# A four-layer graph network on one core: VectorE's wide comparisons split into four of 128 columns, and the first layer's message products into four scalar products

## Chip, cores and metric

The kernel runs on one core of a Trainium2 chip. The metric is the device time of one execution in microseconds. Three executions of the kernel before took 3895.04 to 3897.06 us, with a median of 3895.39 us.

## What is computed

The input is `x`, 3125 nodes by 128 features, and 53125 edges sorted by destination. Four layers follow one another; each takes `h = relu(layernorm(x))` and adds its result to `x`. Cut to what matters:

```
# layer 0: attention with one head
e   = leaky_relu((h@W2.T@a_s)[dst] + (h@W1.T@a_t)[src]);  p = exp(e - segment_max(e, dst)[dst])
out = segment_sum((h@W1.T)[src] * (p / segment_sum(p, dst)[dst])[:, None], dst)
# layer 1: relational sum          relu(h@root + segment_sum(proj[src, rel_type], dst) + bias)
# layer 2: two graph convolutions  segment_sum(h'[src] * norm[:, None], dst), each with a norm over the graph
# layer 3: two attention convolutions with four heads of 32 features
alpha = einsum(q[dst], k[src] + e) / sqrt(32);  p = exp(alpha - segment_max(alpha, dst)[dst])
out   = segment_sum((v[src] + e) * (p / segment_sum(p, dst)[dst]), dst) + h@Ws + bs
```

Every layer thus gathers one row for each edge by `src`, multiplies it in the attention layers, and sums the rows of all edges with the same `dst`.

## The kernel before, in words

The program is written in Bass: each engine has its own instruction list, and semaphores tie the lists together. There is no scheduler; the order on an engine is the order of the code.

Edges lie in tiles of 128, one edge on each partition. Four tiles make a group (`TPG = 4`), eight groups a chunk (`GPC = 8`), and there are 13 chunks, so 104 groups (`NG`). Six passes run over all 104 groups, in this order: attention pass `att0` (layer 0), the linear passes `lin0` (layer 1), `lin1` and `lin2` (layer 2), and the attention passes `att1` and `att2` (layer 3).

In every pass GpSimd (POOL) gathers the rows of a group by four indirect DMAs of 128 rows, one for each tile, with the row numbers of a tile in one column of `srcI` or `relI` in SBUF (line 455 for attention, line 469 for the linear passes). A segment sum is a matmul on TensorE: the gathered rows or messages of a tile times a one-hot matrix of 128 edges by 128 nodes, which says to which node of the tile's window each edge belongs. Four such products of a group are added up in a PSUM bank of 512 columns (`NU`), and VectorE adds the bank to `numS` at the group's base.

VectorE builds these one-hots. `iota_j` is a 128 x 128 tile in which each row holds 0 to 127, and `dstP[:, T]` holds in column t the window position of the node of each edge of tile t. Before the change one `tensor_tensor` makes the four one-hots of a group: 128 x 512 results, both inputs in SBUF and both spread over the missing axis (`tt`, the helper of line 706, is `dve.tensor_tensor`; all its calls stand in the profile under L706, and are told apart by their tiles).

```
tt(Sb[:, s % SBN], iota_j[:].unsqueeze(1).broadcast_to([P, TPG, P]),
   dstP[:, TPG * s:TPG * s + TPG].unsqueeze(2).broadcast_to([P, TPG, P]),
   ALU.is_equal).then_inc(S["s_ready"], 1)
```

In the linear passes `onehots(k)` writes them into `Sl`, a part of the tile `gathered_rows`, eight groups deep and four groups ahead of use; step k of VectorE's loop is `onehots(k + 4)`, a wait for TensorE's product of group k (`rows_used`), and the addition into `numS`. GpSimd runs ahead by up to nine groups (`LRING`).

In the attention passes step s of VectorE's loop is, in order: `head_sums(s - 1)` (layer 3 only), `add_sums(s - 13)` (two additions of 512 columns, the second on 3 or 8 partitions only, `extra_sums_transposed`), `products(s)` (layer 3 only: query times gathered key), one step of the chunk's softmax for some s, `messages(s - 11)`, and one more step of the softmax. `messages` (line 901) multiplies the gathered values by the edges' factors from `pe8` (128 x 512, both inputs in SBUF), then builds the one-hots in `Sb`. In the softmax, `below_maxima` (lines 955 to 972) ends with three small instructions on one partition: L967, L970 and L972. GpSimd may gather for group s once `messages` has passed group s - 24 (att0) or s - 15 (att1, att2) (`msg_ready`, line 453).

TensorE waits for `s_ready` ahead of the segment sums of a group. `node_sums` (line 1292) in the attention passes and `linear` (line 1319) use the one-hots.

Of the kernel before, what the change touches and what calls it, by code (L numbers as in the profile page):

```python
# [31 lines left out]
def gnn_stack_kernel(nc, A, out):  # L32
# [8 lines left out]
    ALU, ACT, AX = mybir.AluOpType, mybir.ActivationFunctionType, mybir.AxisListType  # L41
# [4 lines left out]
    P = 128  # L46
    TPG, GPC = 4, 8
# [15 lines left out]
    SBN = 3  # L63
# [17 lines left out]
    with ctx:  # L81
# [616 lines left out]
        def _(dve):  # L698
            d = Tally(S["dve"])
# [5 lines left out]
            def tt(o, x, y, op):  # L705
                return dve.tensor_tensor(o, x, y, op)  # L706
# [63 lines left out]
            then(tt(R0[:, 130:131], R0[:, 128:129], R0[:, 129:130], ALU.add))  # L770
            dve.tensor_scalar(R0[:, 131:132], R0[:, 130:131], 0.2, None, ALU.mult).then_inc(S["r0_ready"], 1)

            def row_stats(b):
                dve.bn_stats(stats[:, b, :], xN[:, b, :])

# [83 lines left out]
            def attention(a):  # L859
# [41 lines left out]
                def messages(s):  # L901
                    g = s % GPC
                    v = rows_of(a, s)[:, :, a["v0"]:a["v0"] + D].rearrange("p t (h d) -> p t h d", h=H)
                    f = pe8[:, s // GPC % 2, 0:H, TPG * g:TPG * g + TPG].rearrange("p h t -> p t h").unsqueeze(3).broadcast_to([P, TPG, H, D // H])
                    tt(msg[:, s % 2].rearrange("p t (h d) -> p t h d", h=H), v, f, ALU.mult).then_inc(S["msg_ready"], 1)
                    tt(Sb[:, s % SBN], iota_j[:].unsqueeze(1).broadcast_to([P, TPG, P]),
                       dstP[:, TPG * s:TPG * s + TPG].unsqueeze(2).broadcast_to([P, TPG, P]),
                       ALU.is_equal).then_inc(S["s_ready"], 1)

                def self_scores(c):  # L910
                    return QXf[c % 2][:, 0:4 * TPC].rearrange("p (t w) -> p t w", w=4)
# [97 lines left out]
            def linear(p):  # L1009

                for slot in range(NSLOT):
                    dve.wait_ge(S[f"tstored{slot}"], TOTAL[1 + p["k"]][slot])
                if p["k"] == 0:
                    dve.wait_ge(S["zeroed"], 2)

                held = {}

                def onehots(k):

                    K = NG * p["k"] + k  # L1020
                    if k >= GPC:
                        dve.wait_ge(S["rows_used"], K - GPC + 1)
                    tt(Sl[:, k % GPC], iota_j[:].unsqueeze(1).broadcast_to([P, TPG, P]),
                       dstP[:, TPG * k:TPG * k + TPG].unsqueeze(2).broadcast_to([P, TPG, P]),
                       ALU.is_equal).then_inc(S["s_ready"], 1)

                for k in range(AHEAD):
                    onehots(k)
                for k in range(NG):
                    K = NG * p["k"] + k  # L1030
                    if k + AHEAD < NG:
                        onehots(k + AHEAD)
                    if p["k"] == 0 and k % GPC == 0:
                        c = k // GPC
                        dve.wait_ge(S["deg_sqrt"], 14)
                        piece = dinvT[:, c * (NP // NCH):(c + 1) * (NP // NCH)]
                        dve.reciprocal(piece, piece)
                    if k % 4 == 0:
                        held["base"] = load_values(dve, span_baseI[0:1, k:k + 4], f"lin_span_{K}", 4, N)
                    dve.wait_ge(S["rows_used"], K + 1)  # L1040
                    if k:
                        dve.wait_ge(S["lin_used"], K)
                    w = ds(held["base"][k % 4], SPAN)
                    tt(numS[:, w], numS[:, w], NU[k % 2][:], ALU.add).then_inc(S["lin_used"], 1)
                dve.wait_ge(S["lin_used"], NG * (p["k"] + 1))
# [364 lines left out]
```

## Time and profile before

| | |
|---|---|
| median of three executions | 3895.39 us |
| the profiled execution, its own time | 3898.94 us |
| its span, first to last instruction | 3897.1 us |
| GpSimd busy | 2592.9 us, 67% |
| TensorE busy | 2374.4 us, 61% |
| VectorE busy | 1865.3 us, 48%, 3953 instructions |
| ScalarE busy | 587.8 us, 15% |
| granted TensorE clock, mean | 0.697 |
| DMA, mean | 92 GB/s |

The span is what the sum of the prediction is made in; the execution's own time lies 1.84 us over it. A gather is an instruction of GpSimd named DMA_INDIRECT; its time in the profile is that of issuing it on GpSimd, and the rows land later. In the chain of waits "issue" is time in which the engine waited for nothing that the profile shows. Durations of one engine overlap: the next VectorE instruction begins before the one ahead of it has ended, so that the distance of two starts is what an instruction costs in a queue, not its duration.

### The profile page before, as it was taken

How to read it: one execution, taken by the hardware profiler on the slowest of the kernel's cores; microseconds unless marked ns; L12 is line 12 of the kernel's file. 1: busy time of each engine (PE TensorE's matmuls, PEld its weight loads, DVE VectorE, ACT ScalarE, POOL GpSimd, SP SyncE). 2: the span in 40 equal slices, each digit the busy share in tenths (PEclk: the TensorE clock that was granted, in tenths of full speed). 3: DMA queues.
4: the chain of work that ended last, by engine and by line, in shares of the span. 5: the costliest groups of instructions: out<-in, count | busy, mean ns of one | idle time of the engine just before them, and what ended most of it. 6: DMA issues, size and time to landing. Idle time of an engine off the chain costs nothing.

```text
span 3897.1 us, 43873 instructions
## 1 busy us (share of the span) xinstructions
PE 2374.4 (61%) x12256; PEld 1801.0 (46%) x12460; DVE 1865.3 (48%) x3953; ACT 587.8 (15%) x1289; POOL 2592.9 (67%) x2561
## 2 busy tenths in 40 slices
PE   1577766774444464444454444457777776777777
PEld 1455555533333343333333333335656654566665
DVE  4255555633223242222232222236777784777777
ACT  1322222030000020000010000132222202222220
POOL 0477777327777737777747777537777745777773
PEclk9988887885555565555555555567888987888887
DMA  3333333132222212222212222146666626666661
GB/s 75 78 71 73 73 74 69 28 145 53 53 53 53 53 37 53 53 53 53 53 50 53 53 53 53 39 144 173 171 169 169 165 61 183 167 168 171 167 168 35
DMA packets 345055, 356.71 MB, mean 92 GB/s; under 512 B 125614, under 2 KB 267637, under 8 KB 344821
## 3 DMA queue, kind: packets, MB, share of 16 engines
q0 software_dynamic: 93184, 219.12, 21.3%
q1 hardware_dynamic: 245494, 132.86, 13.3%
q10 hardware_dynamic: 6148, 1.93, 0.3%
q8 instruction: 114, 1.87, 0.2%
q14 instruction: 115, 0.94, 0.1%
HBM read 323.81 MB, written 30.05 MB: 91 GB/s over the span
## 4 chain that ended last, share of the span: by engine, by line
POOL 63%; issue 20%; PE 7%; DVE 4%; DMA 4%; SPq 1%; ACT 1%; DVEq 0%; POOLq 0%; ACTq 0%
POOL gathered_rows L455 33%; POOL gathered_rows L469 30%; PE QX L1142 4%; DMA gathered_rows<-key_value_rows,src_index 2%; PE NU L1142 1%; PE MTB L1142 1%; DVE messages L706 1%; SPq L341 0%; DMA open_tiles<-end_ahead_penalty 0%; DVE x_rows L706 0%; PE MID L1180 0%; PE MTB L1180 0%; DVE query_key_products L706 0%; ACT h_transposed L582 0%; DVE extra_sums_transposed L706 0%
## 5 line engine op out<-in xcount | busy, mean ns | idle before, releaser
L1142 PE MATMUL NU<-gathered_rows 128*128 128x128 f32 x2496 | 635.9, 436 | 810.3 <-DMA gathered_rows<-gcn_rows,src_index 539.7
L455 POOL DMA_INDIRECT gathered_rows<-key_value_rows,src_index x832 | 887.3, 1066 | 318.1 <-issue 247.1
L469 POOL DMA_INDIRECT gathered_rows<-gcn_rows,src_index x832 | 786.8, 946 | 346.9 <-issue 252.9
L1142 PEld LDWEIGHTS NU<-gathered_rows 128*128 128x128 f32 x2496 | 553.5, 326 | 992.9 <-issue 985.3
L706 DVE TENSOR_TENSOR sums_transposed<-sums_transposed,NU 128x512 f32 x624 | 425.9, 682 | 1168.2 <-PE NU L1142 1165.1
L455 POOL DMA_INDIRECT gathered_rows<-gat_rows,src_index x416 | 465.7, 1119 | 250.5 <-issue 126.5
L469 POOL DMA_INDIRECT gathered_rows<-relation_rows,src_relation_index x416 | 393.4, 946 | 148.4 <-issue 126.5
L1142 PEld LDWEIGHTS NU<-edge_node_onehot,messages 128*128 128x128 f32 x2496 | 388.3, 222 | 18.2
L1142 PE MATMUL NU<-edge_node_onehot,messages 128*128 128x128 f32 x2496 | 385.7, 306 | 12.2 <-issue 4.3
L1142 PE MATMUL MTB<-edge_node_onehot,edge_factors 128*8 128x128 f32 (+1 forms) x2496 | 350.8, 287 | 0.0
L1142 PEld LDWEIGHTS MTB<-edge_node_onehot,edge_factors 128*8 128x8 f32 (+1 forms) x2496 | 235.4, 94 | 96.5 <-issue 15.4
L618 ACT ACTIVATE window_distance<-dst_in_window_row,minus_partition 128x512 bf16<-128x512 bf16 x312 | 225.1, 722 | 333.1 <-PE QX L1142 307.5
L706 DVE TENSOR_TENSOR query_key_products<-QX,gathered_rows 128x512 f32<-128x512 f32 x208 | 142.1, 683 | 274.9 <-DMA gathered_rows<-key_value_rows,src_index 239.8
L1142 PE MATMUL QX<-query_window,node_edge_onehot 128*128 128x132 f32 (+1 forms) x1248 | 200.9, 303 | 111.6 <-DMA query_window<-query_rows 72.6
L1142 PE MATMUL NU<-start_penalty,zero_weights 128*128 128x512 bf16 x420 | 239.4, 570 | 8.5 <-DVE edge_node_onehot L706 8.3
L1142 PEld LDWEIGHTS QX<-query_window,node_edge_onehot 128*128 128x128 f32 x1248 | 175.0, 215 | 141.0 <-issue 124.1
L706 DVE TENSOR_TENSOR extra_sums_transposed<-extra_sums_transposed,MTB 8x512 f32 (+1 forms) x312 | 209.4, 671 | 55.5 <-PE MTB L1142 55.4
L1142 PE MATMUL QX<-query_window,relation_weights 128*128 128x132 f32 x832 | 164.1, 359 | 87.6 <-issue 34.5
L706 DVE TENSOR_TENSOR gathered_rows<-iota_window,dst_in_window_by_edge 128x512 f32<-128x512 f32 x312 | 212.6, 685 | 6.3 <-DMA relation_rows<-gathered_rows 6.3
L706 DVE TENSOR_TENSOR edge_node_onehot<-iota_window,dst_in_window_by_edge 128x512 f32<-128x512 f32 x312 | 211.2, 677 | 0.0
L706 DVE TENSOR_TENSOR messages<-gathered_rows,edge_factors 128x512 f32<-128x512 f32 x312 | 211.0, 676 | 0.0
L1142 PEld LDWEIGHTS QX<-query_window,relation_weights 128*128 128x128 f32 x832 | 141.9, 255 | 110.2 <-issue 94.2
(250 smaller groups left out, 2228.2 us busy)
## 6 DMA issues: line engine op xcount, KB each, us to landing
query_window<-query_rows SPq DMA_DIRECT2D x832, 66.0 KB
dst_in_window_row<-dst_in_window SPq DMA_DIRECT2D x156, 256.0 KB
gathered_rows<-gcn_rows,src_index POOLq DMA_INDIRECT x832, 2.5
gathered_rows<-key_value_rows,src_index POOLq DMA_INDIRECT x832
relation_rows<-gathered_rows SPq DMA_DIRECT2D x25, 512.0 KB, 2.6
gathered_rows<-gat_rows,src_index POOLq DMA_INDIRECT x416, 2.6
query_window<-gat_target_scores SPq DMA_DIRECT2D x416, 2.0 KB
gathered_rows<-relation_rows,src_relation_index POOLq DMA_INDIRECT x416, 2.5
```

The lines of the kernel that those rows point to most:

```text
L455: pool.indirect_dma_start(out=rows_of(a, s)[:, t, :], out_offset=None, in_=a["table"], in_offset=bass.IndirectOffsetOnAxis(ap=srcI[:, TPG ...
L469: pool.indirect_dma_start(out=lrows[:, TPG * (K % LRING) + t, :], out_offset=None, in_=p["table"], in_offset=bass.IndirectOffsetOnAxis(ap= ...
L618: own.step(act.activation(STa[:, s % 2, :], drow_sb[:, half, q:q + TPG * P], ACT.Square, bias=neg_iota_p[:]))
L706: return dve.tensor_tensor(o, x, y, op)
L1142: return pe.matmul(o, l, r, start=start, stop=stop)
```

## The change

The wide comparison becomes four comparisons of 128 columns, one for each tile. Each has one tensor input, `iota_j` without any spreading, and compares it with a scalar for each partition, one column of `dstP`. The semaphore is raised by the last of the four. It holds in all six passes. In att0 alone, where there is one head, the product of gathered values and factors becomes four products of 128 columns with a scalar for each partition. The messages of att1 and att2 stay as they are. On VectorE, 624 instructions of 512 columns become 2496 of 128, and 104 more become 416. Nothing changes on the other engines, in the data, in the buffers or in the number of semaphore counts.

```
+            def edge_onehots(to, s):
+                for t in range(TPG):
+                    last = dve.tensor_scalar(to[:, t, :], iota_j[:], dstP[:, TPG * s + t:TPG * s + t + 1], None, ALU.is_equal)
+                last.then_inc(S["s_ready"], 1)
...
                 def messages(s):
...
-                    tt(msg[:, s % 2].rearrange("p t (h d) -> p t h d", h=H), v, f, ALU.mult).then_inc(S["msg_ready"], 1)
-                    tt(Sb[:, s % SBN], iota_j[:].unsqueeze(1).broadcast_to([P, TPG, P]),
-                       dstP[:, TPG * s:TPG * s + TPG].unsqueeze(2).broadcast_to([P, TPG, P]),
-                       ALU.is_equal).then_inc(S["s_ready"], 1)
+                    if L3:
+                        last = tt(msg[:, s % 2].rearrange("p t (h d) -> p t h d", h=H), v, f, ALU.mult)
+                    else:
+                        for t in range(TPG):
+                            last = dve.tensor_scalar(msg[:, s % 2, t, :], v[:, t, 0, :],
+                                                     pe8[:, s // GPC % 2, 0, TPG * g + t:TPG * g + t + 1], None, ALU.mult)
+                    last.then_inc(S["msg_ready"], 1)
+                    edge_onehots(Sb[:, s % SBN], s)
...
                 def onehots(k):
...
-                    tt(Sl[:, k % GPC], iota_j[:].unsqueeze(1).broadcast_to([P, TPG, P]),
-                       dstP[:, TPG * k:TPG * k + TPG].unsqueeze(2).broadcast_to([P, TPG, P]),
-                       ALU.is_equal).then_inc(S["s_ready"], 1)
+                    edge_onehots(Sl[:, k % GPC], k)
```

## Rows read from the trace of the kernel before

**Rows 1.** The chain of waits that ended last: shares by engine.

```profile
POOL 63%; issue 20%; PE 7%; DVE 4%; DMA 4%; SPq 1%; ACT 1%; DVEq 0%; POOLq 0%; ACTq 0%
```

**Rows 2.** Stretches: busy PE, PEld, DVE, ACT, POOL, clock, DMA share; att0, att1, att2's tail.

```profile
133.00:726.00 593.00, 409.13 (x2628) 322.69 (x2674) 290.36 (x646) 144.66 (x245) 465.69 (x416) 0.82 0.36 73
2600.00:3153.00 553.00, 410.29 (x2584) 332.62 (x2630) 400.86 (x808) 147.82 (x339) 429.98 (x404) 0.85 0.62 170
3815.00:3870.00 55.00, 42.52 (x284) 31.58 (x287) 42.52 (x91) 0.70 (x4) 7.69 (x12) 0.82 0.02 6
```

**Rows 3.** Costliest groups of instructions: count, busy us, mean ns, idle before.

```profile
L455 POOL DMA_INDIRECT gathered_rows<-key_value_rows,src_index x832 | 887.3, 1066 | 318.1 <-issue 247.1
L469 POOL DMA_INDIRECT gathered_rows<-gcn_rows,src_index x832 | 786.8, 946 | 346.9 <-issue 252.9
...
L455 POOL DMA_INDIRECT gathered_rows<-gat_rows,src_index x416 | 465.7, 1119 | 250.5 <-issue 126.5
...
L706 DVE TENSOR_TENSOR gathered_rows<-iota_window,dst_in_window_by_edge 128x512 f32<-128x512 f32 x312 | 212.6, 685 | 6.3 <-DMA relation_rows<-gathered_rows 6.3
```

**Rows 4.** Timeline of att2: start us, us, instruction. A gather under two wide instructions.

```profile
3321.97 0.67 DVE L706 TENSOR_TENSOR extra_sums_transposed<-extra_sums_transposed,MTB 8x512 f32 x1
...
3323.17 0.67 DVE L706 TENSOR_TENSOR messages<-gathered_rows,edge_factors 128x512 f32<-128x512 f32 x1
3323.23 2.04 POOL L455 DMA_INDIRECT gathered_rows<-key_value_rows,src_index  x1 [0.30 <-issue]
...
3323.77 0.67 DVE L706 TENSOR_TENSOR edge_node_onehot<-iota_window,dst_in_window_by_edge 128x512 f32<-128x512 f32 x1
```

**Rows 5.** Timeline of att2: the same pair behind a pause of VectorE.

```profile
3409.19 0.69 DVE L706 TENSOR_TENSOR query_key_products<-QX,gathered_rows 128x512 f32<-128x512 f32 x1 [3.36 <-DMA gathered_rows<-key_value_rows,src_index]
3409.80 0.68 DVE L706 TENSOR_TENSOR messages<-gathered_rows,edge_factors 128x512 f32<-128x512 f32 x1
3409.92 1.38 POOL L455 DMA_INDIRECT gathered_rows<-key_value_rows,src_index  x1 [0.30 <-issue]
3410.39 0.69 DVE L706 TENSOR_TENSOR edge_node_onehot<-iota_window,dst_in_window_by_edge 128x512 f32<-128x512 f32 x1
```

**Rows 6.** Single instructions by line (min/median/max ns): a comparison with a scalar; a PSUM source.

```profile
L713 DVE TENSOR_SCALAR identity<-iota_window,gcn_small x1: 278/278/278, 9.7 to 9.7; 128x128 f32<-128x128 f32 x1
L817 DVE TENSOR_SCALAR gathered_rows<-QX,inverse_root_degree x12: 350/351/351, 1965.5 to 1979.9; 128x128 f32<-128x128 f32 x12
```

**Rows 7.** Timeline of the setup: eight scalar products in a row, and the next instruction.

```profile
67.38 1.53 DVE L762 TENSOR_SCALAR relation_weights<-query_key_products,relation_coefficients 128x128 f32<-128x128 f32 x8
68.95 0.35 DVE L764 SCALAR_TENSOR_TENSOR relation_weights<-query_key_products,relation_coefficients,relation_weights 128x128 f32<-128x128 f32 x1
```

**Rows 8.** Timeline of att0: a gather under three small instructions and two wide ones.

```profile
508.86 0.27 DVE L967 TENSOR_SCALAR max_change_by_feature<-max_change,chunk_continues 1x128 f32<-1x128 f32 x1
508.94 2.45 POOL L455 DMA_INDIRECT gathered_rows<-gat_rows,src_index  x1 [0.30 <-issue]
509.06 0.21 DVE L970 TENSOR_SCALAR max_change_by_gat_extra<-max_change,chunk_continues 1x2 f32<-1x2 f32 x1
509.19 0.15 DVE L972 COPY tile_last_max<-tile_forward_max 1x4 f32<-1x4 f32 x1
509.26 0.67 DVE L706 TENSOR_TENSOR messages<-gathered_rows,edge_factors 128x512 f32<-128x512 f32 x1
509.87 0.67 DVE L706 TENSOR_TENSOR edge_node_onehot<-iota_window,dst_in_window_by_edge 128x512 f32<-128x512 f32 x1
```

**Rows 9.** Timeline of att0: L967 in the middle of a gather.

```profile
279.10 0.94 POOL L455 DMA_INDIRECT gathered_rows<-gat_rows,src_index  x1 [0.31 <-issue]
...
279.57 0.52 DVE L967 TENSOR_SCALAR max_change_by_feature<-max_change,chunk_continues 1x128 f32<-1x128 f32 x1
```

**Rows 10.** Timeline of the linear passes: a gather and the one-hots over it, twice.

```profile
1036.74 0.94 POOL L469 DMA_INDIRECT gathered_rows<-relation_rows,src_relation_index  x1 [0.30 <-issue]
1037.27 0.68 DVE L706 TENSOR_TENSOR gathered_rows<-iota_window,dst_in_window_by_edge 128x512 f32<-128x512 f32 x1
...
1602.77 0.95 POOL L469 DMA_INDIRECT gathered_rows<-gcn_rows,src_index  x1 [0.30 <-issue]
1603.14 0.68 DVE L706 TENSOR_TENSOR gathered_rows<-iota_window,dst_in_window_by_edge 128x512 f32<-128x512 f32 x1
```

## Prediction, made before the changed kernel ran

> **What bounds the kernel now.** I read the chain of waits first: GpSimd holds 63% of it and its "issue" gaps 20% [rows 1]. The two together are the six passes in which it gathers. TensorE and VectorE run beside it: in att1 VectorE is busy 401 of 553 us and TensorE 410 [rows 2]. So VectorE's own speed is not what counts. What counts is what VectorE does to the gathers.
>
> The groups show that it does something. A gather takes 0.946 us in lin1 and lin2 but 1.066 in att1 and att2 and 1.119 in att0 [rows 3]. Over that floor, 832 x 0.120 = 100 us and 416 x 0.173 = 72 us are lost, nearly all of it in some 290 gathers. The timeline shows where: a gather that starts 0.06 us behind a message product takes 2.04 us, and ends 0.83 us after the end of the one-hots behind that product [rows 4]. Since 0.94 - 0.82 = 0.12, I read it so: GpSimd reads the row numbers from SBUF 0.12 us after its start, and cannot while a VectorE instruction with two SBUF inputs runs. An instruction that starts later costs nothing: in the linear passes one-hots start 0.37 to 0.53 us behind the gather, which takes 0.94 all the same [rows 10].
>
> When GpSimd waits, does it get in between two such instructions? On one timeline it does not [rows 4]; on the other it does [rows 5], since the gather ends 0.82 us after the end of the product (3410.48) and not of the one-hots. I went through all 140 gathers caught under a message product with one-hots right behind: 101 go as in [rows 4], and there the product always takes 0.67 us; 39 go as in [rows 5], and there it takes 0.68. The 0.67 us form always has, since VectorE's last pause, an instruction on few partitions ahead of it (here the addition on 8, each step has one); the other form does not. I call the first kind of queue closed, the second open.
>
> **The change, part by part.** *Price on VectorE.* A comparison with a scalar took 278 ns, the same kind of instruction with a PSUM source 351 [rows 6]; the difference, 73 ns, is about 62 columns at the wide instruction's rate (0.60 us for 512), and says that from SBUF to SBUF it handles two columns at a time. Eight in a row start 1.57 / 8 = 0.196 us apart [rows 7], so four cost 0.784 us against about 0.60 for the wide one (the two starts in [rows 4]): 0.18 us more for each set, 0.37 more in att0 where messages are split as well. VectorE has that room: 401 / 553 = 73% becomes 76% in att1. In the linear passes it idles most of each group. TensorE gets its one-hots four groups ahead there. So VectorE's 624 x 0.18 + 104 x 0.18 = 131 us are priced at nothing, with 3 us for the three tails of 13 groups behind the last gather, in which TensorE and VectorE work alone (42.5 of 55 us each in att2) [rows 2]; the whole of VectorE's extra there would be 9 us. Should that cover go, in a step of the softmax that waits for VectorE, messages would be late next, and GpSimd has a slack of 3 groups.
>
> *Price on GpSimd.* The small instructions of the softmax are of the new kind. One gather starts 0.08 us behind L967 [rows 8]; it ends at 511.39, 0.85 us after the end of the one-hots at 510.54. GpSimd lost three handoffs between small instructions and wide ones, although these three move 128, 2 and 4 columns only. I found eleven places where such a row caught a reading, and it lost in all of them. So an instruction of the new kind also keeps GpSimd out, and a row of them in a closed queue is one closed stretch. They also have a second meeting. L967 starts 0.47 us after a gather does, and takes 0.52 in place of 0.27 [rows 9]: it is held until GpSimd lets go at about 0.72. There GpSimd does something, writing I assume, that wide instructions with two inputs never disturbed. If the new kind is there first, the writing should wait for it. No row shows this; I bound it by nothing from below (a gather loses nothing) and by the rest of the row of instructions from above, and take the reading's behaviour, as the nearest.
>
> att0: a closed stretch is 1.27 us long now (0.60 + 0.67) and becomes 7 x 0.196 + 0.28 = 1.65. The gather's period is 0.946 + 0.30 = 1.25. Now only the reading can be caught, and by up to 1.10 us (less 0.17: start ahead of the gather and reading point): a random start costs 1.10^2 / 2.5 = 0.48 us, measured 72 / 104 = 0.69. After: a start from -0.05 to 0.45 catches the writing (mean 1.23 us, share 0.40), one from 0.45 to 0.72 is itself held and catches the next reading (0.87, 0.22), one after 0.72 catches it too (1.24, 0.38): 1.15 us. The rise is 0.67 against the model, 0.46 against the measured; I take 0.56 x 104 x 0.85 for closed queues = **+50 us**; bounds -60 and +70.
>
> att1 and att2: only the second half is split, so a stretch ends 1.47 - 1.27 = 0.20 us later. Closed queues, 60% there: 0.20 x 208 x 0.6 = +25. In open ones GpSimd slips in between, and the one-hots' own share of today, about 16 us by the end of the wait, falls to 4: -12. Together **+13 us**; bounds -50 and +42.
>
> Linear passes: queues are open, since each addition waits 3.7 us for TensorE on 128 partitions. The first comparison starts where the one-hots start now, and the phase is locked: 280 of 312 start 0.37 to 0.56 us after a gather does, 133 of these before 0.45. These may come ahead of the writing and hold it for the rest of one instruction, about 0.07 us: 312 x 0.48 x 0.07 = **+10 us**; bounds 0 and, if all four hold, 312 x 0.48 x 0.66 = +99.
>
> Sum: 50 + 13 + 10 + 3 = +76 us on 3898.9, so 3975; the median of the runs stands 3.6 us under the profiled execution, which gives 3971.
>
> **The rivals.** *A, faster: GpSimd slips in between any two short instructions.* Then splitting is a cure. Two meetings for each 1.25 us of a row, each waiting 0.1 us on average (half of 0.196): att0 keeps 1.57 x 1.6 x 0.1 x 104 = 26 of 72 us; att1 and att2 keep the message products (0.13 us a group) and 0.125 for comparisons, 53 of 100; with +10 and +3 the sum is -80 and the time 3816. For it: open queues with wide instructions [rows 5], and a gap of 0.13 us between the columns of two scalar instructions. Against it: [rows 8], eleven of eleven. It decides where GpSimd wins over half of the handoffs in closed queues. The Trainium skill, page "SBUF — State Buffer", section "Who interferes with whom", says that the shared pair is held for a whole instruction by whichever of VectorE or GpSimd came first, while the other blocks; by that alone GpSimd would enter at each end, which is this rival's time.
>
> *B, slower still: short instructions shut it out in open queues too.* Then the linear passes pay 99 instead of 10, att1 and att2 42 instead of 13, att0 58 + 3: 3895.4 + 202 = 4097. For it: nothing measured is open and of the new kind. Against: open queues let GpSimd in at 0.08 us of overlap, and the scalar form overlaps its successor as little. The same page of the Trainium skill, section "SBUF: two separate sides", warns that GpSimd cannot write its descriptors under a two-port VectorE instruction; it speaks against this change, and its strongest form is this rival.
>
> *C: the comparison does not run at two columns.* Then it takes no second port, needs about 0.26 us, and nearly all losses but those of layer 3's products go: about -142, 3755. The comparison's 278 ns speak against it [rows 6].
>
> **How the numbers follow.** The forecast (lost handoffs in closed queues only) has 0.50, A 0.28, B 0.17, C 0.03, and 0.02 is left for effects that cancel. A measurement can tell about 0.2%, 8 us. The forecast's own range is 3925 to 4040: linear 0 to +30, att0 +20 to +70, att1 and att2 -10 to +42; 0.02 of it and 0.02 of the rest fall within 0.2%. Faster 0.31, no change 0.04, slower 0.65. The range from 3800 to 4060 holds the forecast and A, and leaves out B and C.
>
> **What would show it.** Right: gathers of att0 at about 1.24 us mean (1.119 + 50 / 416), of att1 and att2 near 1.08, of the linear passes 0.95; comparisons 0.196 us apart; single gathers over 2.5 us under eight scalar instructions; comparisons of 0.5 us where GpSimd was first. Wrong: att0 gathers under 1.05 us (rival A); linear gathers at 1.0 or more (rival B); comparisons of 0.35 us (rival C); VectorE in place of GpSimd in the chain.

## The result and the profile after

The changed kernel takes 3792.16 us (median of 8 runs, 3779.20 to 3796.43) beside 3893.42 us of the kernel before (8 runs): the ratio is 0.9737, 95% interval 0.9724 to 0.9751. The change makes the kernel 2.6% faster, some 101 us. I had forecast 3971 us, slower, with a range from 3800 to 4060.

The profiled execution of after took 3781.85 us, with a span of 3779.7 us. That is 117.4 us under the span of before; the executions themselves spread by 17 us, so 101 us is the effect, and 117 us is what two single traces differ by.

First the page of after: the busy times of the engines, the shares of the chain of waits, and the groups that answer to [rows 3] (count, then busy us, mean ns, idle before).

```profile
PE 2348.6 (62%) x12256; PEld 1785.5 (47%) x12460; DVE 2012.1 (53%) x6137; ACT 588.2 (16%) x1289; POOL 2476.3 (66%) x2561
...
POOL 57%; issue 20%; PE 11%; DVE 7%; DMA 4%; SPq 1%; ACT 1%; DVEq 0%; ACTq 0%; POOLq 0%
...
L455 POOL DMA_INDIRECT gathered_rows<-key_value_rows,src_index x832 | 826.3, 993 | 311.8 <-issue 253.2
L469 POOL DMA_INDIRECT gathered_rows<-gcn_rows,src_index x832 | 787.3, 946 | 347.4 <-issue 253.0
L455 POOL DMA_INDIRECT gathered_rows<-gat_rows,src_index x416 | 409.3, 984 | 249.5 <-issue 124.4
```

GpSimd is still the bound, with 57% of the chain in place of 63% [rows 1]. VectorE now works 147 us more and 2184 instructions more, and none of it shows in the time: the gathers' gain below is the whole difference, so this price lies hidden, as forecast. The gain lies in the gathers. Those of att0 went from 1.119 to 0.984 us [rows 3], 465.7 - 409.3 = 56 us. Those of att1 and att2 went from 1.066 to 0.993, 887.3 - 826.3 = 61 us. In the linear passes nothing moved (946 ns both times). 56 + 61 = 117 us is the whole difference of the spans.

The timeline of after (start us, us, instruction) shows how. First att0, where VectorE ran from the addition on 3 partitions into its row of eight short instructions:

```profile
326.74 0.68 DVE L706 TENSOR_TENSOR extra_sums_transposed<-extra_sums_transposed,MTB 3x512 f32 x1 [0.37 <-PE MTB L1150]
327.03 1.28 POOL L455 DMA_INDIRECT gathered_rows<-gat_rows,src_index  x1 [0.30 <-issue]
327.35 1.01 DVE L915 TENSOR_SCALAR messages<-gathered_rows,edge_factors 128x128 f32<-128x128 f32 x4
328.13 0.94 DVE L776 TENSOR_SCALAR edge_node_onehot<-iota_window,dst_in_window_by_edge 128x128 f32<-128x128 f32 x4
```

The queue is closed in the prediction's sense, and the gather should have waited to the end of the comparisons. It ends at 328.31; by the 0.82 us that it needs from its reading on, it read at 327.49: 0.07 us after the end of the addition (327.42), while the first scalar product had begun. GpSimd won the first handoff. In att2 the same happens at the border of a wide product and the comparisons:

```profile
3387.43 0.67 DVE L706 TENSOR_TENSOR query_key_products<-QX,gathered_rows 128x512 f32<-128x512 f32 x1
3388.03 0.67 DVE L706 TENSOR_TENSOR messages<-gathered_rows,edge_factors 128x512 f32<-128x512 f32 x1
...
3388.37 1.16 POOL L455 DMA_INDIRECT gathered_rows<-key_value_rows,src_index  x1 [0.30 <-issue]
3388.63 0.94 DVE L776 TENSOR_SCALAR edge_node_onehot<-iota_window,dst_in_window_by_edge 128x128 f32<-128x128 f32 x4
```

The product's 0.67 us says that the queue is closed; the gather ends at 3389.53, 0.83 us after the end of the product (3388.70), not of the comparisons as in [rows 4]. But there are still rows in which GpSimd loses several handoffs, behind the softmax's small instructions:

```profile
559.21 0.41 DVE L977 TENSOR_SCALAR max_change_by_feature<-max_change,chunk_continues 1x128 f32<-1x128 f32 x1
559.41 0.22 DVE L980 TENSOR_SCALAR max_change_by_gat_extra<-max_change,chunk_continues 1x2 f32<-1x2 f32 x1
559.54 0.15 DVE L982 COPY tile_last_max<-tile_forward_max 1x4 f32<-1x4 f32 x1
559.61 0.85 DVE L915 TENSOR_SCALAR messages<-gathered_rows,edge_factors 128x128 f32<-128x128 f32 x4
559.88 2.06 POOL L455 DMA_INDIRECT gathered_rows<-gat_rows,src_index  x1 [0.30 <-issue]
560.39 0.86 DVE L776 TENSOR_SCALAR edge_node_onehot<-iota_window,dst_in_window_by_edge 128x128 f32<-128x128 f32 x4
```

To compare kernels I counted in each trace the gathers that came more than 0.03 us late, and those of them that were passed over: at least one VectorE instruction ended in their wait and another went ahead of GpSimd. The table has them for the kernels below too; the times in its last column are medians, and each kernel's ratio to the kernel before stands with its experiment. The counts of gathers passed over are good to some seven in att1 and att2, since a few instructions end within hundredths of a microsecond of the reading.

| kernel | att0: gather ns, late / passed over | att1, att2: gather ns, late / passed over | us |
|---|---|---|---|
| before | 1119, 91 / 70 | 1066, 192 / 79 | 3893.4 |
| after | 984, 60 / 13 | 993, 148 / 34 | 3792.2 |
| comparisons_only | 1044, 69 / 44 | 1002, 169 / 38 | 3813.1 |
| tensor_tensor_128 | 1251, 88 / 81 | 1067, 153 / 75 | 3966.1 |
| immediate_scalars | 1104, 81 / 78 | 1045, 137 / 72 | 3860.9 |
| pause_between | 1044, 81 / 39 | 1000, 166 / 13 | 3807.5 |
| sum_on_128 | 1001, 74 / 9 | 1050, 170 / 66 | 3832.4 |
| immediate_and_sum_on_128 | 982, 31 / 21 | 1034, 133 / 61 | 3812.6 |
| before_all_pauses | 989, 79 / 1 | 1003, 174 / 7 | 3788.1 |
| changed_all_pauses | 958, 58 / 6 | 978, 115 / 0 | 3768.7 |

### The profile page after: what moved, and what is told of

Its sections match the earlier page's. It is cut to its first block, busy times and chain, and to the rows that moved or that the text cites. A ratio compares the mean times of both kernels' runs of the same rounds, so it can differ in the third digit from the quotient of the medians.

```text
span 3779.7 us, 46057 instructions
## 1 busy us (share of the span) xinstructions
PE 2348.6 (62%) x12256; PEld 1785.5 (47%) x12460; DVE 2012.1 (53%) x6137; ACT 588.2 (16%) x1289; POOL 2476.3 (66%) x2561
## 4 chain that ended last, share of the span: by engine, by line
POOL 57%; issue 20%; PE 11%; DVE 7%; DMA 4%; SPq 1%; ACT 1%; DVEq 0%; ACTq 0%; POOLq 0%
POOL gathered_rows L469 31%; POOL gathered_rows L455 25%; PE QX L1150 5%; PE NU L1150 2%; DMA gathered_rows<-key_value_rows,src_index 2%; PE MTB L1150 2%; DVE edge_node_onehot L776 1%; DVE messages L706 1%; DVE query_key_products L706 1%; DVE extra_sums_transposed L706 1%; DVE sums_transposed L706 1%; PE MID L1150 1%; DMA open_tiles<-end_ahead_penalty 0%; SPq L341 0%; DMA gathered_rows<-gat_rows,src_index 0%
## 5 line engine op out<-in xcount | busy, mean ns | idle before, releaser
L455 POOL DMA_INDIRECT gathered_rows<-key_value_rows,src_index x832 | 826.3, 993 | 311.8 <-issue 253.2
L455 POOL DMA_INDIRECT gathered_rows<-gat_rows,src_index x416 | 409.3, 984 | 249.5 <-issue 124.4
L776 DVE TENSOR_SCALAR gathered_rows<-iota_window,dst_in_window_by_edge 128x128 f32<-128x128 f32 x1248 | 280.9, 320 | 6.1 <-DMA relation_rows<-gathered_rows 6.1
L776 DVE TENSOR_SCALAR edge_node_onehot<-iota_window,dst_in_window_by_edge 128x128 f32<-128x128 f32 x1248 | 279.7, 287 | 0.0
```

Of the source, the lines that this page charges most:

```text
L455: pool.indirect_dma_start(out=rows_of(a, s)[:, t, :], out_offset=None, in_=a["table"], in_offset=bass.IndirectOffsetOnAxis(ap=srcI[:, TPG ...
L776: last = dve.tensor_scalar(to[:, t, :], iota_j[:], dstP[:, TPG * s + t:TPG * s + t + 1], None, ALU.is_equal)
```

## Experiments

The question of all of them: who wins the handoff at the end of a VectorE instruction in a closed queue, GpSimd or the next instruction, and is it the length of the next one, its form, or what ran before that decides? Each ratio is to the kernel before as it was timed again beside that run (its median lay between 3882 and 3893 us), so kernels are best compared by their ratios.

### The parts of the change

`comparisons_only` is the changed kernel with the first layer's message product wide again:

```
-                    if L3:
-                        last = tt(msg[:, s % 2]..., v, f, ALU.mult)
-                    else:
-                        for t in range(TPG): ...
+                    last = tt(msg[:, s % 2]..., v, f, ALU.mult)
```

> The changed kernel with the message products of att0 wide again; the comparisons stay split in all passes. Theory 1 (GpSimd gets in at the end of every short instruction, so what a gather can lose is one instruction's length): a wide product of 0.67 us is back in 104 groups, gathers of att0 go from 984 ns to about 1030 (half of them back to the product's own share), +20 us on the changed kernel, near 3812. Theory 2 (the form with one tensor input is what matters, length does not): the same sign, but the product is then the only offender, also near 3812. Theory 3 (my forecast: queues behind an instruction on few partitions stay closed): the product and the four comparisons behind it are one closed stretch of 1.47 us, att0 gathers at 1150 ns or more, over 3860.

Measured: 3813.06 us, ratio 0.9802 (0.9776 to 0.9828). The comparisons alone bring (1 - 0.9802) x 3893 = 77 us of the 101, the scalar products the rest; this is what the first two theories expected and not the third, which was my forecast's. In att0 the gathers passed over rise from 13 to 44: in 35 of these the handoff lost is that between the addition on 3 partitions and the wide product. This is the handoff that the scalar products win back.

`linear_only` is the kernel before with only the comparisons of the linear passes split:

```
-                    tt(Sl[:, k % GPC], iota_j[:]..., dstP[:, TPG * k:TPG * k + TPG]..., ALU.is_equal).then_inc(S["s_ready"], 1)
+                    edge_onehots(Sl[:, k % GPC], k)
```

> The kernel before with the comparisons split in the three linear passes alone. Theories 1 and 2: nothing to gain there, since the gathers of the linear passes are at 946 ns already, and nothing to lose if a short instruction never holds a gather's writing: 3893, within 3 us. Rival B of the prediction and my forecast's linear term: +10 to +99 us, gathers at 954 ns or more.

Measured: 3888.29 us, ratio 1.0004 (0.9994 to 1.0014). The linear passes neither pay nor gain.

### Is it the length or the form?

`tensor_tensor_128` keeps the count and size of the short instructions, but each has two tensor inputs, the second a column spread over 128:

```
-                    last = dve.tensor_scalar(to[:, t, :], iota_j[:], dstP[:, TPG * s + t:TPG * s + t + 1], None, ALU.is_equal)
+                    last = tt(to[:, t, :], iota_j[:], dstP[:, TPG * s + t:TPG * s + t + 1].broadcast_to([P, P]), ALU.is_equal)
```

> The changed kernel with the same split, but each short instruction is again a tensor_tensor of 128 columns with two inputs in SBUF (the scalar column spread over the 128). Theory 1 (length): as fast as the changed kernel within 10 us, 3785 to 3800, gathers of att0 near 990 ns. Theory 2 (the one-input form): four of them in a row block like the wide one, att0 gathers near 1110 and those of att1 and att2 near 1060 ns, 3880 or more.

Measured: 3966.1 us, ratio 1.0208 (1.0191 to 1.0225): slower than before. Length alone cures nothing. Its timeline in att0:

```profile
339.90 0.68 DVE L706 TENSOR_TENSOR extra_sums_transposed<-extra_sums_transposed,MTB 3x512 f32 x1 [0.34 <-PE MTB L1150]
340.00 3.02 POOL L455 DMA_INDIRECT gathered_rows<-gat_rows,src_index  x1 [0.31 <-issue]
340.50 0.88 DVE L706 TENSOR_TENSOR messages<-gathered_rows,edge_factors 128x128 f32<-128x128 f32 x4
341.31 0.88 DVE L706 TENSOR_TENSOR edge_node_onehot<-iota_window,dst_in_window_by_edge 128x128 f32<-128x128 f32 x4
```

The place is that of 327.03 above, but the gather ends at 343.02, 0.83 us after the end of the last comparison (342.19). It lost eight handoffs. This is the closed stretch of the prediction, but for another form of instruction than the changed kernel's.

`immediate_scalars` keeps the form with one tensor input, but the scalar stands in the instruction, in place of a column of SBUF that is fetched. Its one-hots and first-layer messages thus have other values; all else is the same. The granted clock of its trace is 0.702, beside 0.705 in the trace of after.

```
-                    last = dve.tensor_scalar(to[:, t, :], iota_j[:], dstP[:, TPG * s + t:TPG * s + t + 1], None, ALU.is_equal)
+                    last = dve.tensor_scalar(to[:, t, :], iota_j[:], 5.0, None, ALU.is_equal)
...
-                            last = dve.tensor_scalar(msg[:, s % 2, t, :], v[:, t, 0, :], pe8[:, s // GPC % 2, 0, TPG * g + t:TPG * g + t + 1], None, ALU.mult)
+                            last = dve.tensor_scalar(msg[:, s % 2, t, :], v[:, t, 0, :], 0.5, None, ALU.mult)
```

> The changed kernel with the scalar of each short instruction written into the instruction (compare with 5.0, multiply by 0.5) in place of a column of SBUF; the one-hots and the first layer's messages thus have the wrong values, the shapes, counts and waits are the same. Theory 1: it is the fetch of the scalar for each partition that makes a gap between two instructions in which GpSimd gets in. Then a row of immediate scalars is a closed stretch like the row with two tensor inputs, and att0 gathers rise from 0.984 us to 1.1 or more, time over 3850. Theory 2: one tensor input in place of two is enough. Then att0 gathers stay at or under 0.99 us and the time is 3775 to 3800.

Measured: 3860.91 us, ratio 0.9939 (0.9915 to 0.9962). By the ratios (0.9939 - 0.9737) that is 2.0% of the kernel before, some 79 us, behind the changed kernel. Its timeline in att0:

```profile
331.97 0.68 DVE L706 TENSOR_TENSOR extra_sums_transposed<-extra_sums_transposed,MTB 3x512 f32 x1 [0.41 <-PE MTB L1149]
...
332.58 0.61 DVE L915 TENSOR_SCALAR messages<-gathered_rows 128x128 f32<-128x128 f32 x4
...
332.81 1.74 POOL L455 DMA_INDIRECT gathered_rows<-gat_rows,src_index  x1 [0.30 <-issue]
...
333.12 0.61 DVE L776 TENSOR_SCALAR edge_node_onehot<-iota_window 128x128 f32<-128x128 f32 x4
```

The gather ends at 334.55, 0.82 us after the end of the comparisons (333.73): again a closed stretch. So the fetched scalar is what opens a closed queue here. The rows tell what it costs: four instructions take 0.61 us and a single one 0.21, so they start (0.61 - 0.21) / 3 = 0.13 us apart; with a fetched scalar it is 0.196 [rows 7]. I read it so that GpSimd gets in during these 0.06 us, but no run shows that. The distance of two starts is not enough by itself: the two-input instructions of `tensor_tensor_128` start 0.20 us apart as well (340.50 to 341.31 for four), and GpSimd is passed over. Nor does the fetched form open every closed queue. In att1 and att2 of after, 35 gathers were caught under a message product with the comparisons right behind it and an instruction on few partitions ahead of it in VectorE's unbroken run; 22 of them entered at the product's end and 13 did not. In `immediate_scalars` 3 of 53 did.

### What closes a queue, and what opens it

`pause_between` is the kernel before, wide, with a wait of VectorE for its own message product ahead of the one-hots:

```
                     tt(msg[:, s % 2]..., v, f, ALU.mult).then_inc(S["msg_ready"], 1)
+                    dve.wait_ge(S["msg_ready"], b + s + 1)
```

> The kernel before, unsplit, with VectorE waiting between the message product and the one-hots of an attention group for the product's own semaphore. Theory 1 in its form of handoffs (a gather that waits enters at any real gap): the longest block falls from 1.27 us to 0.67, gathers of att0 go from 1119 to about 1030 ns and those of att1 and att2 from 1066 to about 1010: 37 + 47 us less, near 3810, although VectorE gets 0.1 us more in each group. Against it: if gaps do not matter and only the wide instructions' total time does, 3893 to 3900.

Measured: 3807.54 us, ratio 0.9791 (0.9774 to 0.9807). Not one instruction is shorter here, and some 80 of the 101 us are gained. In att1 and att2 the gathers passed over fall from 79 to 13.

`sum_on_128` tries the condition that the prediction read off [rows 4] and [rows 5], the instruction on few partitions. It is the kernel before with the second addition on all 128 partitions (and its PSUM bank cleared over all of them once a pass):

```
-                    tt(extS[0:ex, w], extS[0:ex, w], MTB[0:ex, 0:SPAN], ALU.add).then_inc(S["ex_used"], 1)
+                    tt(extS[:, w], extS[:, w], MTB[:, 0:SPAN], ALU.add).then_inc(S["ex_used"], 1)
```

> The kernel before with one edit: the second addition of each attention step (3 or 8 partitions) runs over all 128 partitions. Theory 1 (what the prediction assumed): an instruction on few partitions since VectorE's last pause makes the queue closed. Then message products take 0.68 us in place of 0.67, nearly every gather caught under a message product enters at its end, att0 gathers fall from 1.119 to about 1.04 us mean, att1 and att2 from 1.066 to about 1.01, and the time is about 3810 (as with the pause, 3807.5). Theory 2: the few partitions are a mere companion, and it is the back-to-back order of two-input instructions that closes a queue. Then the gathers stay at 1.119 and 1.066 and the time stays within 15 us of the kernel before.

Measured: 3832.4 us, ratio 0.9861 (0.9845 to 0.9878). That is 55 us for an addition of the same length. In att0 passed over falls from 70 to 9. Among the gathers whose reading fell under a message product with the one-hots right behind it, those with an instruction on few partitions in VectorE's unbroken run lost the handoff in 119 of 119 cases in the kernel before and in 50 of 50 here; those without one lost it in 0 of 48 and in 1 of 71. Part of the gain has a second source. The addition on 3 partitions holds a gather by itself when a message product stands right behind it: of the gathers of att0 whose reading fell into the middle of such an addition, 5 of 5 came late in the kernel before and 19 of 19 in the changed kernel. With the addition on 128 partitions none came late, 0 of 16 here and 0 of 19 in `changed_sum_on_128`. Before a query-key product the addition on 8 partitions held none of 23 (before); what makes that difference is open. Its timeline in att2, at a gather caught under a message product behind the addition, where [rows 4] showed a loss:

```profile
2740.69 0.68 DVE L706 TENSOR_TENSOR extra_sums_transposed<-extra_sums_transposed,MTB 128x512 f32 x1
...
2741.29 0.69 DVE L706 TENSOR_TENSOR query_key_products<-QX,gathered_rows 128x512 f32<-128x512 f32 x1
2741.89 0.68 DVE L706 TENSOR_TENSOR messages<-gathered_rows,edge_factors 128x512 f32<-128x512 f32 x1
2741.97 1.43 POOL L455 DMA_INDIRECT gathered_rows<-key_value_rows,src_index  x1 [0.30 <-issue]
...
2742.49 0.69 DVE L706 TENSOR_TENSOR edge_node_onehot<-iota_window,dst_in_window_by_edge 128x512 f32<-128x512 f32 x1
```

The product takes 0.68 us, and the gather ends at 2743.40, 0.83 after the product. The time missed the 3810 expected, since att1 and att2 hardly changed (66 passed over). I looked at the unbroken run of VectorE ahead of each of the 75 late gathers that lost a handoff in this kernel: in 67 of them an instruction on one or a few partitions stands in it, of the softmax (lines 947, 967 to 972) or of the rescaling (989), as here:

```profile
3279.88 0.27 DVE L967 TENSOR_SCALAR max_change_by_feature<-max_change,chunk_continues 1x128 f32<-1x128 f32 x1
3279.96 2.62 POOL L455 DMA_INDIRECT gathered_rows<-key_value_rows,src_index  x1 [0.30 <-issue]
3280.08 0.21 DVE L970 TENSOR_SCALAR max_change_by_extra<-max_change,chunk_continues 1x8 f32<-1x8 f32 x1
3280.21 0.15 DVE L972 COPY tile_last_max<-tile_forward_max 1x4 f32<-1x4 f32 x1
3280.28 0.67 DVE L706 TENSOR_TENSOR messages<-gathered_rows,edge_factors 128x512 f32<-128x512 f32 x1
3280.89 0.67 DVE L706 TENSOR_TENSOR edge_node_onehot<-iota_window,dst_in_window_by_edge 128x512 f32<-128x512 f32 x1
```

`immediate_and_sum_on_128` sets both against each other: the closing row form of `immediate_scalars`, with the addition on 128 partitions.

```
+                    last = dve.tensor_scalar(to[:, t, :], iota_j[:], 5.0, None, ALU.is_equal)
...
+                    tt(extS[:, w], extS[:, w], MTB[:, 0:SPAN], ALU.add).then_inc(S["ex_used"], 1)
```

> Short instructions with the scalar written into them (values wrong as in immediate_scalars), and the second addition on all 128 partitions. If a queue is closed only by an instruction on few partitions, and the scalar's fetch is only what opens a closed one, then rows behind the addition are open for this form too: att0 gathers fall from 1.104 to under 1.00 us and only gathers behind the softmax's small instructions (about one in each chunk) still lose several handoffs; att1 and att2, where those small instructions close the queue as before, keep 1.02 to 1.04 us; time 3800 to 3825. If the immediate form closes queues by itself, att0 gathers stay at 1.09 or more and the time at 3850 or more.

Measured: 3812.62 us, ratio 0.9819 (0.9787 to 0.9852); att0 from 1104 to 982 ns, and passed over from 78 to 21. So the form with an immediate does not close a queue by itself. An instruction on few partitions closes it; a pause opens it, and a fetched scalar does so in most places.

### A long instruction over the rest of a gather

`copies_in_linear` is the kernel before with a copy of 512 columns (one tensor input) ahead of the one-hots of the linear groups (300 of 312, all but the first four of each pass); nothing uses its result.

```
                     if k + AHEAD < NG:
+                        to = msg[:, 1]... if k % 2 else prod[:, 0]
+                        dve.tensor_copy(to, msg[:, 0]...)
                         onehots(k + AHEAD)
```

> The kernel before with one VectorE copy of 128 x 512 columns from SBUF to SBUF (one tensor input, two columns at a time, about 0.35 us) added ahead of the one-hots of each of the 312 linear groups; its result is used by nothing. What a long instruction of the scalar form's port use does to the writing phase of a gather. Theory W (the prediction's assumption): it holds the gather's writing for its rest, so linear gathers rise from 0.946 to 1.0 or more, +20 to +60 us. Theory N: a gather that has read its row numbers goes on beside it, gathers stay at 0.95 or under 0.96, and the time rises by under 8 us.

Measured: 3901.29 us, ratio 1.0037 (1.0025 to 1.0050), +14 us, between the two theories' ranges (over 20 and under 8 us). Three places of its timeline, with the copy 0.31, 0.44 and 0.52 us behind the gather's start:

```profile
1527.10 0.94 POOL L469 DMA_INDIRECT gathered_rows<-gcn_rows,src_index  x1 [0.30 <-issue]
1527.41 0.42 DVE L1033 COPY query_key_products<-messages 128x512 f32<-128x512 f32 x1
...
1511.90 0.99 POOL L469 DMA_INDIRECT gathered_rows<-gcn_rows,src_index  x1 [0.30 <-issue]
1512.34 0.42 DVE L1033 COPY messages<-messages 128x512 f32<-128x512 f32 x1
...
1501.50 0.94 POOL L469 DMA_INDIRECT gathered_rows<-gcn_rows,src_index  x1 [0.30 <-issue]
1502.02 0.67 DVE L1033 COPY messages<-messages 128x512 f32<-128x512 f32 x1
```

The first costs the gather nothing, the second 0.04 us, and the third is itself held, 0.67 in place of 0.42 us. Over all linear gathers: 126 with a copy that starts 0.30 to 0.40 us behind lose nothing, 95 at 0.40 to 0.45 lose 0.019 us each, 46 at 0.45 to 0.50 lose 0.061. What counts is whether the copy ends later than about 0.82 us after the gather's start. So the gather has a second phase, which wants to begin at about 0.5 us and can wait to 0.82 at no cost. The remaining 14 us of the 17 that these gathers grew by are 246 places where the one-hots, pushed later by the copy, lie over the next gather's reading. A comparison of 0.28 us that starts ahead of 0.52 ends by 0.80, so it never costs. The linear passes of after show it, here with a row of four that starts 0.45 us behind the gather:

```profile
1504.29 0.94 POOL L469 DMA_INDIRECT gathered_rows<-gcn_rows,src_index  x1 [0.30 <-issue]
1504.74 0.87 DVE L776 TENSOR_SCALAR gathered_rows<-iota_window,dst_in_window_by_edge 128x128 f32<-128x128 f32 x4
```

### A version faster than both

Three kernels add to the changed kernel. `changed_sum_on_128` has the addition on 128 partitions (the edit above).

> The changed kernel with the same edit (second addition on all 128 partitions). Theory 1: the rows of scalar form that still lose handoffs (single gathers of 1.6 to 2.6 us) do so because a few-partition instruction stands ahead of them; they go, att0 gathers fall from 0.984 to about 0.96 us, att1 and att2 from 0.993 to about 0.97, and the time is about 3765. Theory 2: nothing changes but the addition's own cost; 3785 to 3800.

Measured: 3787.26 us, ratio 0.9734 (0.9718 to 0.9751): no difference from the changed kernel's 0.9737. Att0 gains (972 ns), but in att1 and att2, where the softmax's small instructions close the queues, the gathers are no shorter (1002 ns); 13 of them lose three handoffs, 16.8 us in all. My expectation of 3765 was wrong.

`changed_pause_ahead` adds a pause ahead of the messages:

```
                 def messages(s):
+                    if L3 and s + LAG - 1 < NG:
+                        dve.wait_ge(S["k_used"], kb + s + LAG)
+                    elif s >= 2:
+                        dve.wait_ge(S["ex_used"], b + s - 1)
```

> The changed kernel with a pause of VectorE ahead of the messages (it waits for its own preceding instruction to have ended). If a pause is what lets GpSimd in, gathers caught behind the additions or the products in att1 and att2 enter there in place of waiting through the message product, and the rows of scalar form in att0 start in an open queue: gathers of att0 0.96 us in place of 0.984, of att1 and att2 0.97 in place of 0.993, time 3765 to 3775. Rival: the remaining waits are the rest of whatever single instruction is caught, which a pause does not shorten; gathers within 0.01 of the changed kernel's, 3785 to 3800.

Measured: 3773.81 us, ratio 0.9698 (0.9679 to 0.9717). The interval lies wholly below that of the changed kernel.

`changed_all_pauses` adds three more:

```
-                    dve.tensor_copy(rin[:, 0:HEADS, 0:1], SF[:, 0:HEADS, TPC:TPC + 1])
+                    then(dve.tensor_copy(rin[:, 0:HEADS, 0:1], SF[:, 0:HEADS, TPC:TPC + 1]))
...
+                        dve.wait_ge(S["ex_used"], b + s - LAG)
                         products(s)
...
                     last.then_inc(S["msg_ready"], 1)
+                    if L3:
+                        dve.wait_ge(S["msg_ready"], b + s + 1)
```

> The changed kernel with a pause of VectorE at each place where a queue closed: ahead of the messages, behind the softmax's small instructions on one partition, behind the second addition (ahead of the products), and in att1 and att2 between message product and comparisons. Theory (a few-partition instruction closes the queue until the next pause): the cases with two or more lost handoffs go, gathers of att0 0.96 us, of att1 and att2 0.97, time 3760 (3750 to 3770). Rival: the pauses slow VectorE's rounds so that TensorE or GpSimd waits for it; gathers short, but the time no better than 3774 of the single pause.

Measured: 3768.66 us, ratio 0.9702 (0.9673 to 0.9730). Of 115 late gathers in att1 and att2 none is passed over any more. The chain of waits of its page:

```profile
POOL 53%; issue 19%; PE 12%; DVE 10%; DMA 4%; SPq 1%; ACT 1%; DVEq 0%; ACTq 0%; POOLq 0%
```

The time lies within the 3750 to 3770 expected. But against the single pause the gathers are 11 us shorter in the traces while the ratio is the same, and VectorE holds 10% of this chain. So the rival holds in part: shorter gathers no longer come out as time. Either version is some 0.4% under the changed kernel (0.9698 / 0.9737), clear of noise for the single pause; the interval of `changed_all_pauses` overlaps that of the changed kernel by a little.

`before_all_pauses` has the same pauses in the kernel before, with wide instructions.

> The kernel before (wide instructions) with the same pauses. If the handoffs are all that the change mended, wide instructions with pauses lose only the rest of the instruction that is caught: by the count of gathers caught (92 in att0, 192 in att1 and att2, 0.3 us each at most) gathers of att0 1.02 us, of att1 and att2 0.99, time 3795 (3785 to 3805), as fast as the changed kernel. Rival: the short form has a worth of its own, and the time stays over 3805.

Measured: 3788.07 us, ratio 0.9752 (0.9717 to 0.9786), which includes the changed kernel's ratio. Wide instructions with pauses are as fast as short ones without: handoffs are what the change mended. With the same pauses short instructions still shorten the gathers, from 989 to 958 ns in att0; that a gather caught then waits for the rest of a shorter instruction is my explanation, not tested by itself.

## Why the prediction was wrong, step by step

**The bound, the floor and the loss held.** GpSimd is the bound, its gathers lose time only to VectorE, and the difference of 117 us between the spans is the difference of the gathers.

**The handoffs held.** Closed and open queues, told by the 0.67 and 0.68 us forms, proved to be what they were called: with the addition on 128 partitions GpSimd gets in, and with a pause too. In the prediction's rows the few partitions were only seen beside the loss; `sum_on_128` showed them to be its cause. The Trainium skill, page "SBUF — State Buffer", section "Who interferes with whom", says that the other engine blocks for a whole instruction. By that GpSimd enters when the instruction ends; the traces agree for open queues (at most 7 of 174 late gathers passed over in att1 and att2 of `before_all_pauses`) and not for closed ones (eight handoffs lost at 340.00 in `tensor_tensor_128`).

**VectorE's price held.** 131 us were forecast and 147 measured, all hidden. Four comparisons that nothing holds take 0.87 us, which is three times 0.196 plus 0.28.

**The step that failed** is the one from [rows 8] to the forecast: "So an instruction of the new kind also keeps GpSimd out, and a row of them in a closed queue is one closed stretch." The eleven places behind it were rows of small instructions of one partition, with wide ones of two inputs after them. An instruction on one partition is what closes a queue; that it was also of the scalar form said nothing of a scalar fetched for 128 partitions. The form that does make a closed stretch is the one with two tensor inputs (3966 us) and the one with an immediate (3861 us). With a fetched scalar, GpSimd is passed over in 13 places in att0, not in all. So att0 gave -56 us and not +50 (bounds -60 and +70), and att1 and att2 -61 and not +13 (bounds -50 and +42, missed by 11). I had the argument for the other side in hand, the gap between two scalar instructions, and rated it at 0.28.

**The linear term** of +10 us (0 to 99) came out as +0.7. Its premise, that the second phase of a gather waits like the reading and pays for it, was wrong: it can be put off by about 0.3 us at no cost, and a comparison of 0.28 us that starts within a gather's first half microsecond does not reach further.

**Rival A** named the side, gave 3816 where 3792 was measured, and had the mechanism in part: "any two short instructions" was too wide, since GpSimd does not slip in between short ones with two tensor inputs (3966 us) or with an immediate (3861 us) in a closed queue. The rival's sum kept 26 us in att0 (measured 16) and 53 in att1 and att2 (39), and carried the linear 10. Its meetings "for each 1.25 us of a row, each waiting 0.1 us" were too many: GpSimd enters at the head of a row in most cases, and then the row waits for it. As for the other signs: att0 gathers under 1.05 us was named as that of rival A, and is what came; linear gathers stayed at 0.946, so rival B is out; comparisons took 0.28, so rival C is out.

**Left open:** what in the fetch of a scalar lets GpSimd in; why behind the softmax's instructions on one partition even rows with fetched scalars lose several handoffs (five at 559.88), where behind the addition they lose one at most; and what spreads single executions of after by 17 us.

## What to carry to other kernels

Where GpSimd issues gathers beside a busy VectorE, look in the timeline at what ends a long gather: if it is the end of a later instruction than the one it was caught by, the queue shuts GpSimd out. Then a wait of VectorE for its own last instruction, the fetched-scalar form, or an addition over all partitions in place of a few won time back here (80, 101 and 55 us), and its price stayed hidden while VectorE had room. And a condition read from a handful of places carries over to a new form of instruction only if the form was the same in what matters; one kernel with the form turned about would have shown it.

## What the runs showed of the hardware

- An instruction of VectorE on few partitions (1, 3 or 8 here) makes later ones in the unbroken run, if they have two SBUF inputs or an immediate, keep GpSimd out: 119 of 119 handoffs from message product to one-hots were lost behind such an instruction and 0 of 48 without one. The same addition on 128 in place of 3 or 8 partitions is worth 55 us (3832.4 beside 3887.7), with the passed-over gathers in att0 down from 70 to 9.
- A scalar fetched for each partition costs 0.06 us an instruction (0.196 apart in place of 0.13), and lets GpSimd in at most places: a ratio of 0.9737 in place of 0.9939.
- A gather (0.944 us alone) reads at 0.12 us, and wants SBUF again from about 0.5 to 0.75 us, by the instructions of VectorE that it holds: a copy that came at 0.52 took 0.67 in place of 0.42. This second phase could be put off to about 0.82 us without a loss: copies that ended by then cost nothing, and those that ended 0.05 to 0.1 us later cost 0.061 us each.
